# Feed-forward block with global quantisation scales: which up-projection tiles are kept, in what order the products come, and seven products on GpSimd

**Profiler page.** The page is one execution under the profiler, slowest core; times in us unless marked ns, Lnnn a source line. Parts: engine busy times, 40 slices in busy tenths (PEclk is TensorE's granted clock), DMA queues, the critical chain, the costliest instruction groups (busy, mean ns, idle before and its releaser), DMA issues.

```text
span 524.6 us, 7290 instructions
## 1 busy us (share of the span) xinstructions
PE 477.4 (91%) x2342; PEld 286.0 (55%) x2342; DVE 448.2 (85%) x632; ACT 332.4 (63%) x438; POOL 170.8 (33%) x185
## 2 busy tenths in 40 slices
PE   8589499899999998799999699999997994999996
PEld 7454356556565667444444344444433442888886
DVE  2989999999999998799999899999889989554552
ACT  2436666877786655555554789997699774534330
POOL 0767778898989773391000000000000000000000
PEclk9889699999999999799999799999999898899999
DMA  8900010010101001000000000000000001144343
GB/s 331 428 9 0 1 41 21 20 41 21 42 21 40 30 32 60 2 1 0 0 0 0 2 0 0 1 0 0 1 0 0 0 0 40 42 135 147 120 135 105
DMA packets 11874, 24.49 MB, mean 47 GB/s; under 512 B 1221, under 2 KB 5957, under 8 KB 11466
## 3 DMA queue, kind: packets, MB, share of 16 engines
q1 hardware_dynamic: 11552, 24.12, 12.9%
q10 hardware_dynamic: 298, 0.09, 0.1%
HBM read 14.77 MB, written 9.44 MB: 46 GB/s over the span
## 4 chain that ended last, share of the span: by engine, by line
DVE 29%; PE 26%; ACT 4%; issue 4%; DVEq 1%; POOL 0%; ACTq 0%; POOLq 0%
PE PSUM L735 14%; PE PSUM L657 11%; DVE gmax L1341 6%; DVE gmax L1369 6%; DVE BIG L1379 5%; DVE gmax L1336 4%; ACT WORK L1014 1%; DVE WORK L1386 1%; ACT WORK L1018 1%; DVE BIG L1189 1%; DVE gmax L1443 1%; PE PSUM L584 1%; DVE BIG L1438 1%; ACT BIG L774 0%; DVE WORK L1139 0%
## 5 line engine op out<-in xcount | busy, mean ns | idle before, releaser
L657 PE MATMUL PSUM<-XQ,WT 128*128 (+1 forms) x936 | 208.7, 386 | 10.2 <-DVE WT L1089 4.7
L657 PEld LDWEIGHTS PSUM<-XQ,WT 128*128 128x128 f16 x936 | 92.3, 99 | 126.1 <-issue 11.0
L516 PE MATMUL PSUM<-BIG 128*128 128x512 f32 x216 | 98.0, 593 | 0.8 <-POOL BIG L405 0.8
L735 PE MATMUL PSUM<-WT,XQ 128*128 128x256 f16 x648 | 72.1, 275 | 0.0
L735 PEld LDWEIGHTS PSUM<-WT,XQ 128*128 128x128 f16 x648 | 63.8, 99 | 8.3 <-issue 0.2
L469 POOL PARTITION_ALL_REDUCE tot<-amax x3 | 1.1, 357 | 201.1 <-DVE amax L1283 201.1
L516 PEld LDWEIGHTS PSUM<-BIG 128*128 128x128 f32 x216 | 39.9, 191 | 38.3 <-issue 37.1
L1189 DVE RECIPROCAL BIG<-BIG 128x512 f32<-128x512 f32 x18 | 59.9, 3330 | 0.1
L928 ACT COPY BIG<-PSUM 128x512 f32 (+1 forms) x54 | 31.5, 584 | 32.4 <-PE PSUM L657 32.4
L1043 ACT ACTIVATE WORK<-BIG,sc 128x1536 int16 (+1 forms) x17 | 26.7, 1573 | 34.2 <-DVE XQ L1480 34.2
L1139 DVE TENSOR_TENSOR_SCAN WORK<-PSUM,WORK 128x256 f32<-128x256 f32 x64 | 44.5, 738 | 4.5 <-issue 3.1
(11 more groups left out here) (153 smaller groups left out, 731.8 us busy)
## 6 DMA issues: line engine op xcount, KB each, us to landing
h_scratch<-WORK SPq DMA_DIRECT2D x18, 256.0 KB, 2.0
XQ<-h_scratch SPq DMA_DIRECT2D x18, 256.0 KB, 2.7
out<-WORK SPq DMA_DIRECT2D x16, 256.0 KB, 2.2
XQ<-in_txt SPq DMA_DIRECT2D x1, 2560.0 KB, 23.2
BIG<-in_tokx SPq DMA_DIRECT2D x3, 768.0 KB, 6.7
BIG<-in_proj SPq DMA_DIRECT2D x1, 1024.0 KB, 14.8
XQ<-in_txt SPq DMA_DIRECT2D x1, 1024.0 KB, 16.8
BIG<-in_wg SPq DMA_DIRECT2D x1, 768.0 KB, 10.3
```

What stands on the lines that cost most here:

```text
L516: last = nc.tensor.matmul(PSUM[:, bank, :], projT[n][:, ih, oh * P:(oh + 1) * P], x[ih], start=(ih == 0), stop=(ih == CH - 1))
L657: last = nc.tensor.matmul(PSUM[:, m, :], wT[a][:, ih, m * P:(m + 1) * P], xq[:, bass.ds(j, 1), 2 * b:2 * b + 2, ih, :].rearrange("p j r t ...
L735: last = nc.tensor.matmul(PSUM[:, p, s * C:(s + 1) * C], op[p][b][:, m, s * P:(s + 1) * P], wdT[a][:, m, :], start=(m == 0 and k == 0), st ...
```

**Starting point.**

| what | value |
|---|---|
| time, median | 524.98 us |
| profiled execution, own time | 526.46 us |
| its span | 524.6 us |
| VectorE idle in 293.10 to 375.40 | 82.30 - 79.23 = 3.07 us |
| last operation of VectorE ahead of the barrier's total starts | 375.13 us |
| first conversion of the second pass starts | 376.56 us |
| last conversion of the second pass ends | 441.57 us |
| VectorE's last operation ahead of the total over `o` starts | 444.92 us |
| first matmul of the down projection starts | 448.51 us |

**Reference program.**

```python
def act_qdq(x):
    qmax = 2.0 ** (ACT_BITS - 1) - 1.0
    scale = jnp.maximum(jnp.max(jnp.abs(x)) / qmax, 1e-12)
    return jnp.clip(jnp.round(x / scale), -qmax - 1.0, qmax) * scale
...
x = act_qdq(x)
up = act_qdq(x @ lpbq_dequant(w_up).T)
gate = act_qdq(x @ lpbq_dequant(w_gate).T)
sig = fixed_qdq_u16(jax.nn.sigmoid(gate))
gate = act_qdq(gate * sig)
o = act_qdq(gate * up)
return o @ lpbq_dequant(w_down).T
...
h = _L0_tok_ref(x, L0_tok_W, L0_tok_b, L0_tok_pos_emb)
h = jnp.concatenate([h, txt], axis=1)
h = h + _L0_attn_ref(_layernorm(h, axis=-1), L0_attn_time_decay, L0_attn_time_first, L0_attn_time_mix, L0_attn_Wk, L0_attn_Wv, L0_attn_Wr, L0_attn_Wo)
h = h + _L0_ffn_ref(_layernorm(h, axis=-1), L0_ffn_w_gate, L0_ffn_w_up, L0_ffn_w_down)
return h
```

**Modification.**

- `up` of the last tile (8) stays in its six PSUM banks over the barrier and is read there by the second pass, which takes this tile first.
- `up` of tiles 4 and 7 is copied to SBUF by ScalarE in the first pass, in five units (two of three blocks, three of two blocks), and their maxima are taken from the copies. Part of it lies in the parts of XQ whose inputs TensorE has used. In the second pass these five units stand between the halves of the six tiles that are computed again (0, 1, 2, 3, 5, 6).
- Of the 23 products seven, all three blocks wide, are done by GpSimd on int32 operands; ScalarE writes the gate factor over the gate in place and the `up` factor to a wider buffer. VectorE takes all maxima, now of int32 products.
- Two maxima of the gate (`gate_top`) that stood in the last tile of the first pass stand in its first tile and in tile 4.
- Loops of TensorE, ScalarE and VectorE over the tiles are written out.

```diff
-NU = 2 * NF + 4
+NU = 2 * NF + 5
 LN_EPS = 1e-5
 K_EPS = 1e-16
-KEPT = 2
+KEPT = (4, 7)
+LAST = 8
+AGAIN = (0, 1, 2, 3, 5, 6)
+ON_POOL = (3, 5, 8, 10, 13, 15, 18)
...
-        gq = [WORK[:, k * U:(k + 1) * U].bitcast(I16) for k in (0, 1, 12, 8)]
-        sq = [WORK[:, (2 + k) * U:(3 + k) * U].bitcast(U16) for k in range(2)]
-        sg = [WORK[:, (4 + 2 * k) * U:(6 + 2 * k) * U] for k in range(2)]
-        up_kept = WORK[:, 8 * U:8 * U + M * FT].rearrange("p (m t) -> p m t", m=M)
+        gq = [WORK[:, k * U:(k + 1) * U].bitcast(I16) for k in (0, 1, 2, 7)]
+        sq = [WORK[:, (3 + k) * U:(4 + k) * U].bitcast(U16) for k in range(2)]
+        sg = [WORK[:, 5 * U:7 * U], WT[:, 0:2 * HID]]
+        kept_tiles = [[(0, WORK[:, 8 * U:12 * U])],
+                      [(0, WORK[:, 12 * U:12 * U + 2 * FT])]
+                      + [(2 + 2 * k, XQ[:, t * 4 * C:(t + 1) * 4 * C]) for k, t in enumerate(KEPT)]]
+        def kept(j, a, b):
+            first, where = [part for part in kept_tiles[KEPT.index(j)] if part[0] <= a][-1]
+            return where[:, (a - first) * FT:(b - first) * FT].rearrange("p (m t) -> p m t", t=FT)
...
+        uq_wide = [s.bitcast(I32) for s in sg]
...
+        KEPT_UNITS = [(KEPT[0], 0, 3), (KEPT[0], 3, 6), (KEPT[1], 0, 2), (KEPT[1], 2, 4), (KEPT[1], 4, 6)]
+        def product_units():
+            flat = [(LAST, a, b) for n, p, a, b in first_units()]
+            for k, j in enumerate(AGAIN):
+                flat.append((j, 0, 3))
+                flat += KEPT_UNITS[k:k + 1]
+                flat += [(j, 3, 6)] if j < AGAIN[-1] else [(j, m, m + 1) for m in range(3, 6)]
+            return [(n, *unit) for n, unit in enumerate(flat)]
+        PRODUCTS = product_units()
+        def on_pool(n):
+            return n in ON_POOL
+        def nth(n):
+            return sum(on_pool(k) == on_pool(n) for k in range(n + 1))
+        def unit_of(j, m):
+            return next(n for n, t, a, b in PRODUCTS if t == j and a <= m < b)
+        def multiplied(n):
+            return (S["o_pool"] if on_pool(n) else S["o_dve"], nth(n))
+        def factor_pair(n):
+            _, j, a, b = PRODUCTS[n]
+            size, k = (b - a) * FT, (nth(n) - 1) % 2
+            return (gate(j, a, b).bitcast(I32), uq_wide[k][:, 0:size]) if on_pool(n) else (g2q[k][:, 0:size], uq[k][:, 0:size])
...
+            def gate_times_up(n, j, a, b):
+                pool.wait_ge(S["g2q_ready"], n + 1)
+                pool.wait_ge(S["uq_ready"], n + 1)
+                nc.gpsimd.tensor_tensor(gate(j, a, b).bitcast(I32), *factor_pair(n), ALU.mult).then_inc(S["o_pool"], 1)
+            for unit in PRODUCTS:
+                if on_pool(unit[0]):
+                    gate_times_up(*unit)
...
             def up_max_free(j, m):
-                if later(j):
+                if isinstance(j, int) and j - 1 in KEPT:
+                    pe.wait_ge(S["u_kept"], next(n for n, (t, a, b) in enumerate(KEPT_UNITS) if t == j - 1 and m < b) + 1)
+                elif later(j):
                     if m % 3 == 0:
                         pe.wait_ge(S["u_max"], 2 * j - 1 + m // 3)
                 elif m < 4:
...
                 else:
                     pe.wait_ge(S["g_sb"], M * (NF - 1) + m + 1)
-            loop(pe, NF, lambda j: product(j, wuT, S["u_psum"], up_max_free))
-            def up_free(j, m, before):
-                if not later(j):
-                    pe.wait_ge(S["u_kept"], m + 1)
-                elif isinstance(j, int) and j == 1:
-                    pe.wait_ge(S["uq_ready"], min(m, 3) + 1)
-                elif m % 3 == 0:
-                    pe.wait_ge(S["uq_ready"], 2 * (j - 1) + before + m // 3 + 1)
-            for a, b, before in ((0, 1, 0), (1, 2, 0), (2, KEPT + 2, 2), (KEPT + 2, NF - 1, 4)):
-                if b - a == 1:
-                    product(a, wuT, S["d_psum"], lambda j, m: up_free(j, m, before))
-                else:
-                    with pe.Fori(a, b) as j:
-                        product(j, wuT, S["d_psum"], lambda j, m: up_free(j, m, before))
+            loop(pe, KEPT[0] + 1, lambda j: product(j, wuT, S["u_psum"], up_max_free))
+            for j in range(KEPT[0] + 1, NF):
+                product(j, wuT, S["u_psum"], up_max_free)
+            def up_free(j, m):
+                pe.wait_ge(S["uq_ready"], unit_of(([LAST] + list(AGAIN))[AGAIN.index(j)], m) + 1)
+            for j in AGAIN:
+                product(j, wuT, S["d_psum"], up_free)
...
+            def keep(j, p):
+                for t, a, b in KEPT_UNITS:
+                    if t == j and (a > 0) == p:
+                        act.wait_ge(S["u_psum"], M * j + b)
+                        nc.scalar.copy(kept(t, a, b), PSUM[:, a:b, :]).then_inc(S["u_kept"], 1)
...
-            with act.Fori(0, (NF - 3) // 2) as k:
-                tile(2 * k + 1, 2 * k + 2, 0)
-                tile(2 * k + 2, 2 * k + 3, 2)
-            tile(NF - 2, NF - 1, 0)
+            for j in range(1, NF - 1):
+                first_half, second_half = at(j)
+                sigmoid(*first_half, "gq_ready", j + 3)
+                keep(j, 0)
+                sigmoid(*second_half, "gq_dve", j + 1, at(j + 1)[0])
+                keep(j, 1)
             third, fourth = at(NF - 1)
-            fourth = (*fourth[:-1], 0)
-            for (n, p, a, b, j, q), made, count in ((third, "gq_ready", NF + 2), (fourth, "gq_dve", NF)):
-                sigmoid(n, p, a, b, j, q, made, count)
-                for m in range(a, b):
-                    act.wait_ge(S["u_psum"], M * (NF - 1) + m + 1)
-                    nc.scalar.copy(up_kept[:, m, :], PSUM[:, m, :]).then_inc(S["u_kept"], 1)
-                if p == 1:
-                    act.wait_ge(S["g_top"], 1)
-                    nc.scalar.activation(top_q[:], top[:, 0:1], ACT.Copy, scale=col("gate_factor")).then_inc(S["top"], 1)
-                    act.wait_ge(S["top"], 1)
-                    nc.scalar.activation(top[:, 1:2], top_q[:], ACT.Sigmoid, scale=col("gate_step")).then_inc(S["top"], 1)
-                    act.wait_ge(S["top"], 2)
-                    nc.scalar.activation(top_s[:], top[:, 1:2], ACT.Copy, scale=SIGQ).then_inc(S["top"], 1)
-            def factors(n, p, a, b, j, up):
-                if not (isinstance(n, int) and n < 2):
-                    act.wait_ge(S["o_ready"], n - 1)
-                nc.scalar.activation(g2q[p][:, 0:(b - a) * FT], gate(j, a, b), ACT.Copy,
-                                     scale=col("g2_factor")).then_inc(S["g2q_ready"], 1)
-                if up is PSUM:
-                    act.wait_ge(S["d_psum"], M * j + b)
-                nc.scalar.activation(uq[p][:, 0:(b - a) * FT].rearrange("p (m t) -> p m t", t=FT), up[:, a:b, :], ACT.Copy,
+            sigmoid(*third, "gq_ready", NF + 2)
+            sigmoid(*fourth, "gq_dve", NF)
...
+            def factors(n, j, a, b):
+                g2_int, up_int = factor_pair(n)
+                if nth(n) > 2:
+                    act.wait_ge(multiplied(n)[0], nth(n) - 2)
+                nc.scalar.activation(g2_int, gate(j, a, b), ACT.Copy, scale=col("g2_factor")).then_inc(S["g2q_ready"], 1)
+                if j in AGAIN:
+                    act.wait_ge(S["d_psum"], M * AGAIN.index(j) + b)
+                up = kept(j, a, b) if j in KEPT else PSUM[:, a:b, :]
+                nc.scalar.activation(up_int.rearrange("p (m t) -> p m t", t=FT), up, ACT.Copy,
                                      scale=col("up_factor")).then_inc(S["uq_ready"], 1)
...
+            for unit in PRODUCTS:
+                factors(*unit)
...
-            def up_max(j, p, up):
-                nc.vector.tensor_reduce(gmax[:, 1, bass.ds(2 * j + p, 1)], up[:, 3 * p:3 * p + 3, :], AX.XY, ALU.max,
+            def up_max(j, p):
+                if j in KEPT:
+                    for n, (t, a, b) in enumerate(KEPT_UNITS):
+                        if t == j and (a > 0) == p:
+                            dve.wait_ge(S["u_kept"], n + 1)
+                            k = 2 * NF if b == M and b - a == 2 else 2 * j + p
+                            nc.vector.tensor_reduce(gmax[:, 1, k:k + 1], kept(t, a, b), AX.XY, ALU.max,
+                                                    apply_absolute_value=True).then_inc(S["u_max"], 1)
+                    return
+                k = 2 * j + p
+                dve.wait_ge(S["u_psum"], M * j + 3 * p + 3)
+                nc.vector.tensor_reduce(gmax[:, 1, k:k + 1], PSUM[:, 3 * p:3 * p + 3, :], AX.XY, ALU.max,
                                         apply_absolute_value=True).then_inc(S["u_max"], 1)
-            def gate_buffer(n):
-                return gq[n % 4 if n < 2 * NF + 1 else 0]
...
                 if n == 0:
-                    dve.wait_ge(S["u_psum"], 3)
-                    up_max(0, 0, PSUM)
+                    gate_top(*units(NF - 1)[0], NF - 1)
+                if n == 1:
+                    up_max(0, 0)
                 if n == 2:
                     gate_top(*units(NF - 2)[1], NF - 2)
```

(120 more changed lines are left out.)

**Predicted.** VectorE was taken to set the first pass's pace and ScalarE's conversions to bound the second. The sum was 525 - 11 (second pass) - 1.7 (gate maximum) + 1 (copies) + 2.5 (collisions, waits) = 515.8 us, between 511.5 and 521.

**Outcome.** Change in run time: -0.88%.

The changed kernel takes 521.24 us (median of four executions, 518.98 to 522.39) beside 525.19 us for the kernel before (four executions): a ratio of 0.9912, 95% interval 0.9889 to 0.9934. It is about 4 us faster; 515.8 us was forecast, with a range of 511.5 to 521, which the median is just above.

The account below looks back on a forecast made before the run.

Parts of the forecast that it names:

- some 1 us: First pass: of about 3 us more copies on ScalarE, some 1 us was expected to reach VectorE around tile 7.
- The maximum of the gate in VectorE's first wait: First pass: a 1.7 us maximum put into VectorE's 2.60 us wait for TensorE, bringing the barrier up to 1.7 us earlier.
- The second pass: ScalarE's conversions become the bound at 54 us; with a 3.4 us tail about 57.5 us instead of 68.3, 11 us less.
- the tail behind its last conversion: End of the second pass: 3.4 us behind ScalarE's last conversion, added to its 54 us.
- GpSimd's product: Second pass: 2.78 us each, as measured in f32; seven are 19.4 us, easily hidden if they run beside VectorE.
- Collisions: Second pass: VectorE-GpSimd collisions, late TensorE blocks and waits in the fixed order together give back 2 to 3 us.
- The rival of the forecast: Second pass: int32 products several times slower hold VectorE off, 12 + 7 x 2 us, ending about 530 us; slower had chance 0.07.
- TensorE: Second pass: TensorE falls from eight tiles to six, about 46 us, and its weight on the end goes.

**Why the prediction was wrong.**

The main cause of the measured outcome: the change shortened the second pass by 8.6 us (69.88 to 61.29), by the seven products on GpSimd and the two kept tiles together, and lengthened the first pass, the time between the closing maxima of the gate stage and of this pass, by 2.3 us in one trace and 3.8 us in another (81.72 to 83.98 and 85.48), because ScalarE's copies of tiles 4 and 7 stand ahead of its next sigmoid and wait there for TensorE. With the copies moved behind the sigmoid, the maxima taken from PSUM instead of from the copies, and one maximum of the gate out of their way, the first pass took 80.46 us and the kernel 515.3 us instead of 521.3; the second pass stayed at 61.26 us. The place of the copies and the source of the maxima were changed together, so their shares are not shown apart; of VectorE's 4.64 us of waits, 0.37 us was for a copy itself and the rest for sigmoids.

- **The step that failed**: of about 3 us of extra copies on ScalarE, "some 1 us" was to reach VectorE, around tile 7. The amount of copying was about right: 5.8 us on ScalarE in place of 3.3 before. But it was counted as a load on an engine with some slack, while what costs is the place in the order. A copy needs TensorE's newest blocks, which are ready only just before VectorE wants them; ScalarE runs ahead of VectorE, so it stands still for 2.41 us at tile 4 and 1.66 us at tile 7, and its lead is gone. VectorE then waited 4.64 us in four places. Without any kept tile it had no such wait and the first pass took 78.93 us: the term of 1 us measured 5.0 to 6.5 us with the copies where they stand, and 1.5 us with the copies behind the next sigmoid.
- **The loop through three engines** was not seen. VectorE's delay made TensorE wait 2.87 us ahead of tile 6, and it came back at 1.2 GHz for 3.0 us in one trace and 6.0 us in another; the later blocks of tile 7 made ScalarE's copy there wait 1.66 and 3.17 us, and VectorE's waits came to 4.64 and 6.06 us. Without kept tiles the longest wait of TensorE that the timeline names in the pass was 1.23 us, and its clock stayed up behind it. Two more kernels with these copies, one without products on GpSimd and one with only the maximum of the gate moved, fall between: 3.9 and 3.7 us at 1.2 GHz, and 4.88 us of waits in each. So the longer the low clock lasted, the longer VectorE waited, in single traces. The changed kernel's executions lie between 518.2 and 522.4 us; that this loop makes the whole spread is only argued, as what the lower clock costs was not tried by itself.
- **The maximum of the gate in VectorE's first wait** was to give up to 1.7 us, and gave more. From the close of the gate stage to the first product of tile 1 VectorE took 17.68 us before and 16.66 us after, with one more maximum of 1.67 us in it, so the whole wait of 2.60 us went: the rest was filled for the most part by a product of 0.6 us that now stands ahead of the maximum of `up`. The gain is 2.7 us, and without any kept tile the first pass was 2.8 us shorter than before (78.93 against 81.72). This made the miss smaller: the first pass was forecast as -1.7 + 1 = -0.7 us, and was -2.8 + 5.0 = +2.3 us in one trace and -2.8 + 6.5 = +3.8 us in the other.
- **The second pass** was forecast at 57.5 us from its first conversion plus 2 to 3 us of collisions and waits, some 60 us, where it took 68.3 before. It took 59.8. ScalarE set the pace as forecast, busy for 20.93 of 21.00 us. The 2 to 3 us came out at 2.3, in part by luck: ScalarE waited for no block of TensorE, though late blocks were among the reasons given. It waited 1.16 us for VectorE near the end, and the tail behind its last conversion took 4.4 us and not 3.4. With no product on GpSimd the pass took 66.71 us instead of 61.28, and the kernel 525.95 us: all that the change gives at the end is gone without them.
- **GpSimd's product** was taken as 2.78 us, from a product in which one operand was a small table read repeatedly; it took 3.45 us. It was hidden all the same, since ScalarE needed 5.8 us for two units. The section "3.1 Elementwise — side-by-side cycle accounting" of the Trainium skill's page "GPSIMD Engine Reference" has a two-input operation at about 2.6 cycles an element; with that page's 1.2 GHz an estimate for 1536 elements is 3.3 us, and the trace of the int32 product agrees to 4%; the f32 product with the repeated operand, at 2.78 us, is quicker than that.
- **Collisions** were in the sum without a price. VectorE's wide products took 2.02 us on average in the pass, and 1.75 us with none on GpSimd: over seven of them 1.9 us, and 0.6 us on three narrower ones. One that began 0.61 us before GpSimd's ended took 2.22 us, and one that began 0.87 us before took 2.48 us in the other trace: both ended 1.61 us behind GpSimd's, nearly their full length, so VectorE was held until GpSimd was done. Maxima, with one input, kept 1.74 us. The Trainium skill agrees in "SBUF — State Buffer", section "Who interferes with whom": a VectorE instruction with two SBUF inputs contends with a GpSimd instruction that reads SBUF, and one with at most one SBUF input, outside the modes that use two ports, does not. The rival of the forecast, in which GpSimd's products are several times slower and the kernel ends at about 530 us, did not come: they took 3.45 us, the maxima ran beside them, and a collision cost VectorE no more than the 0.6 to 0.9 us that were left of GpSimd's product. That rival's sum does not come out either: 12 + 7 x 2 = 26 us on top of 515.8 would be 542 us.
- **TensorE** was rightly said to lose its weight on the end with six tiles. How much weight it would have with eight was not seen: with no tile kept and all else as changed, the second pass took 73.35 us, more than before the change, with TensorE busy for 46.00 of 46.00 us in the stretch looked at. The old kernel computed tile 0 again during the barrier. A last tile that stays in PSUM forbids that: in the kernel with no tile kept TensorE stood still for 5.3 us at the barrier and then worked at 1.2 GHz for 3.4 us. The two kept tiles pay for this, and more: with them the pass took 61.3 us.

By medians the kernel took 5.4 us more than forecast (521.24 against 515.8). By spans, of which that of the kernel before is of an execution 1.5 us above its median, 524.6 - 9.2 = 515.4 us was forecast. The trace whose time is the median's has 519.5, 4.1 us more. Its first pass is 4.5 us over the forecast, which had 0.7 us less than before; its second pass is 0.2 us under; and the rest is of the size by which two traces of one kernel differ outside the passes (1.1 us behind the second pass).

**What to carry to other kernels.**

Work that is given to an engine with slack must also be given a place: an in-order engine that runs ahead loses its whole lead if the new piece waits for the newest result of another engine, here 4.6 us of waits for 2.5 us of added copying. Put such a piece behind the work that the pacing engine needs next, and look for what must move with it: the copies moved alone won 3.0 of 6.0 us. And when a stage is relieved, count what the old order did in the shadow of the barrier, for a buffer that is kept full over it takes that shadow away.

**What the runs showed of the hardware that was not expected.**

- After the same idle time of 2.87 us TensorE stayed at 1.2 GHz for 3.0 us in one execution and 6.0 us in another of the same kernel; ScalarE's next wait for it was 1.66 us in the one and 3.17 us in the other.
- An int32 product of 128x1536 on GpSimd took 3.45 us; one in f32 with a repeated small operand 2.78 us.
- VectorE's maxima over int32 took as long as over f32 (1.74 and 1.75 us), and its product from int16 to int32 as long as to f32 (1.75 us with GpSimd idle).
